# LayerNorm statistics brought to row form by one transposing product and a DRAM round trip, with a new order of the side work

## What was changed

Groups "R" are gone for chunks 2, 1 and 0, and with them their `dg` and `rowev`. In their place stand two groups "T". One multiplies the statistics of chunk 2 (12 columns), the other those of chunks 1 and 0 together (24 columns), by a 128x128 unit matrix, so that tokens come to lie along the free axis. ScalarE copies the 12 or 24 rows of 128 values to `TR` (`tev`), three DMAs store them to DRAM (`rwst`), and one DMA for each chunk loads them from there to all 128 partitions of `ROWS` (`rwld`). `xu` waits for that load. The attention list starts three slots later; the starts and spacings in slots of the normalisations (`PROD`), of the sums for Wv (`d_unit`, `wcomb`, `wlod`) and of some loads are new, and `blo` of the last group "B" of a chunk is placed at a fixed slot rather than in the list of side work.

```diff
     if _J == 3:
-        GROUPS.append(("K", 0, 0))
+        GROUPS += [("T", 1, 0), ("K", 0, 0)]
     GROUPS.append(("C", _J, 0))
-    if _J == 3:
-        GROUPS += [("R", 2, _r) for _r in range(3)]
     for _i in range(ND):
...
             GROUPS.append(("S", 4 * _J + _jj, _c))
-        if (_J, _c) == (1, 1):
-            GROUPS += [("R", 0, _r) for _r in range(3)]
     if _J == 3:
-        GROUPS += [("R", 1, _r) for _r in range(3)]
+        GROUPS.append(("T", 2, 0))
 _vg = [("V", _u, _jj) for _u in range(14) for _jj in range(4)]
...
         return [0.5] * ND
-    if kind == "R":
-        return [4.0]
+    if kind == "T":
+        return [1.0]
     if kind in ("X", "Z"):
...

-ASTART = 0
+ASTART = 3
 AMID = 700
...
     _q, _r = divmod(_p, 8)
-    PROD[_p] = (0, gend("R", 2, 2) + 3 + 19 * _r, gend("R", 1, 2) + 4 + 25 * _r, gend("R", 0, 2) + 4 + 14 * _r)[_q]
+    PROD[_p] = (0, gend("T", 1, 0) + 14 + 18 * _r, gend("T", 2, 0) + 14 + 24 * _r, 526 + 14 * _r)[_q]

 EXP0 = (gend("X", 0, 0) + 12) // 16 * 16 + 8.5
-WV0 = gend("B", 0, 7) + 4
+WV0 = max(gend("B", 0, 7) + 4, PROD[31] + 28 + 34 * 3 + 36)

...
         return max(PROD[23] + 26, 372) + 38 * n
-    return PROD[31] + 26 + 27 * (n - 4)
+    return PROD[31] + 28 + 34 * (n - 4)

...
         t = GEND[q] + 2
-        if kind == "R":
-            if b == 0 and a < 2:
-                extra.append((max(GEND[q - 1] - 7, PROD[15] + 10 if a == 1 else 513), "dg", a))
-        elif kind == "B":
-            extra.append((t + 2, "blo", (a, b)))
+        if kind == "B":
+            if b == 7:
+                dve.append((t + 1.5, "blo", (a, b)))
+            else:
+                extra.append((t + 2, "blo", (a, b)))
         elif kind == "S":
...
     for kt in range(4):
-        t = WV0 + 42 * kt
-        sp.append((t - (1 if kt == 0 else 30), "wvld", kt))
+        t = WV0 + 40 * kt
+        sp.append((WV0 - 1 if kt < 2 else t - 26, "wvld", kt))
         for i in range(7):
-            extra.append((t + 8 + 4.5 * i, ("wcomb", "wlod")[i % 2], 4 * kt + i // 2 if i % 2 == 0 else 3 * kt + i // 2))
+            extra.append((t + 10 + 5 * i, *(("wcomb", 4 * kt + i) if i < 4 else ("wlod", 3 * kt + i - 4))))
         for i in range(3):
-            act.append((t + 4 + 2 * i, "whd", 3 * kt + i))
+            act.append((t + 26 + 2 * i, "whd", 3 * kt + i))
     extra.append((gend("S", 3, 3) + 40, "bvd", 0))
...
             sp.append((t + 6.5, "dst", 4 * n + i))
-        t = max(d_unit(n) - 6, at["dcomb", 4 * n - 1] + 6.7 if n % 4 else 0)
+        t = max(d_unit(n) - 11, at["dcomb", 4 * n - 1] + 6.7 if n % 4 else 0)
         if n % 4 == 0:
...
     for l, (u, kind, i) in enumerate(VLOADS):
-        if l == 0:
-            t = at["wcomb", 15] + 8
-        elif l < 4:
-            t = at["wcomb", 15] + 8 + l
+        if l < 4:
+            t = at["wlod", 11] + 6 + l
         else:
...

+    rst_at = {}
     for p, t in PROD.items():
-        sp.append((t - 5, "xtld", p))
+        sp.append((t - 12 if p < 18 else max(t - 12, rst_at[p - 2] + 2.5), "xtld", p))
         t = at["xn", p]
...
             sp.append((r + 2, "rst", p))
+            rst_at[p] = r + 2
         t = max(t + 8, at["col", p] + 1.5, r + 1.5)
...
             act.append((t, "rbev", 0))
-        elif kind == "R":
-            act.append((t, "rowev", (a, b)))
+        elif kind == "T":
+            act.append((t, "tev", a))
+            sp.append((t + 1, "rwst", a))
+            sp.append((t + 3, "rwld", 3 - a))
         elif kind == "B":
...
             dve.append((at["smax", (3, 3)] + 1, "mx", 0))
-            pool.append((at["smax", (3, 3)] + 2, "gmax", 0))
+            pool.append((at["smax", (3, 3)] + 5, "gmax", 0))
             act.append((t, "negm", 0))
...
                 act.append((t, "oz", b))
-                t0 = max(t, SLOT2[3 * NF, b] + 1) + 3
+                t0 = max(t, SLOT2[3 * NF, b] + 1) + 3 + 8 * b
                 (dve if b % 2 == 0 else pool).append((t0, "o0add", b))
...
             act.append((t + 1.5, "sqrt", 4 + s // 9))
+    sp.append((517, "rwld", 0))
     sp.append((gend("S", 3, 3) + 7, "bvld", 0))
...
     hP_h = dram("hP", [NSG, 128, 2, CW], BF16, "Internal")
+    hR_h = dram("hR", [3, 16, 128], F32, "Internal")
     hN_h = dram("hN", [2, ND, 128, CW], F32, "Internal")
...
     NA = small("NA", [128, 16])
-    MR = small("MR", [128, 3, 16])
+    MR = [small(f"MR{i}", [128, 3, n]) for i, n in enumerate((4, 4, 8))]
     PRD = small("PRD", [128, 8])
...
     HXR = [small(f"HXR{i}", [128, CW]) for i in range(2)]
+    TR = sb("TR", off[0] - 2048, [24, 128], F32)
     ACQ = [sb("ACQ0", ST_AT, [128, D], F32), sb("ACQ1", off[0] - 4096, [128, D], F32)]
...
     d_sld, d_pst, d_p = ring("d_sld", 4), ring("d_pst", 4), ring("d_p", 8)
+    d_rst, d_rld = sem("d_rst"), d_cst
+    CST_LANDED, ROWS_3 = 16, 3
     d_wv, d_hf, d_hx = ring("d_wv", 2), ring("d_hf", 5), ring("d_hx", 2)
...
                 w.wait_ge(a_rc, 2)
-            elif kind == "R":
-                w.wait_ge(a_row, n_row(a, b))
+            elif kind == "T":
+                w.wait_ge(a_row, ROWS_3 + a)
             elif kind == "B":
...
                 att_free(q)
-                if kind == "R":
-                    row(a, b, ps).then_inc(p_a, 1)
+                if kind == "T":
+                    cols = STATS[a]
+                    rows = 3 * (cols.stop - cols.start)
+                    w.wait_ge(v_st, 15 * (a + 1))
+                    w.wait_ge(d_cst, 16)
+                    tensor.matmul(ps[0:rows, 0:128], MR[a][:].rearrange("p r t -> p (r t)"), EYE, start=True, stop=True).then_inc(p_a, 1)
                     yield
...
         def rowev(c, r):
-            if c == 3:
-                ps = PB[7]
-                w.wait_ge(p_row, r + 1)
-            else:
-                q = GIDX["R", c, r]
-                ps = PB[att_bank(q)]
-                w.wait_ge(p_a, q + 1)
-            scalar.activation(ROWS[c][:, r, :], ps[:], AF.Copy).then_inc(a_row, 1)
+            w.wait_ge(p_row, r + 1)
+            scalar.activation(ROWS[c][:, r, :], PB[7][:], AF.Copy).then_inc(a_row, 1)
+
+        def tev(i):
+            q, rows = GIDX["T", i, 0], 3 * (STATS[i].stop - STATS[i].start)
+            w.wait_ge(p_a, q + 1)
+            w.wait_ge(d_rst, 48 * (i - 1))
+            scalar.activation(TR[0:rows, :], PB[att_bank(q)][0:rows, 0:128], AF.Copy).then_inc(a_row, 1)

...
                 hh(i)
-            elif name == "rowev":
-                rowev(*i)
+            elif name == "tev":
+                tev(i)
             elif name == "sqrt":
...
             mean, var, ve, sq, na = MV[:, cols, 0], MV[:, cols, 1], VE[:, cols], SQ[:, cols], NA[:, cols]
-            r1, r2 = MR[:, 1, cols], MR[:, 2, cols]
+            r1, r2 = MR[i][:, 1, :], MR[i][:, 2, :]
             w.wait_ge(v_st, 15 * i + s)
...
             elif s == 1:
-                ins = vector.tensor_copy(MR[:, 0, cols], mean)
+                ins = vector.tensor_copy(MR[i][:, 0, :], mean)
             elif s == 2:
...
             w.wait_ge(d_cst, 16)
-            if c == 1:
-                w.wait_ge(g_hs, 16)
-            elif c == 0:
-                w.wait_ge(a_cq[0], NF)
-                w.wait_ge(a_cq[1], NF)
-            w.wait_ge(v_st, 15 * (1 if c == 3 else 2 if c == 2 else 3))
+            w.wait_ge(v_st, 15)
             for r in range(3):
...
                 vector.tensor_tensor(rows, EYE.unsqueeze(1).broadcast_to([128, 4, 128]),
-                                     MR[:, r, 4 * c:4 * c + 4].unsqueeze(2).broadcast_to([128, 4, 128]),
+                                     MR[0][:, r, :].unsqueeze(2).broadcast_to([128, 4, 128]),
                                      ALU.mult).then_inc(v_dg, 1)
...
                 w.wait_ge(d_xt[p % 2], 16 * (p // 2 - 3))
-            w.wait_ge(a_row, n_row(c, 2))
+            if c == 3:
+                w.wait_ge(a_row, 3)
+            else:
+                w.wait_ge(d_rld, CST_LANDED + 16 * (3 - c))
             w.wait_ge(a_xh, p - 1)
...
         n_lo(15)
-        dg(2)

...
                 stats(*i)
-            elif name == "dg":
-                dg(i)
             elif name == "blo":
...

+        def rwst(i):
+            cols = STATS[i]
+            n = cols.stop - cols.start
+            w.wait_ge(a_row, ROWS_3 + i)
+            for r in range(3):
+                sync.dma_start(out=hR_h[r, cols, :], in_=TR[r * n:r * n + n, :]).then_inc(d_rst, 16)
+
+        def rwld(c):
+            w.wait_ge(d_rst, 48 if c == 2 else 96)
+            if c == 2:
+                w.wait_ge(p_n, 16)
+            elif c == 1:
+                w.wait_ge(g_hs, 16)
+                w.wait_ge(v_xn, 16)
+            else:
+                w.wait_ge(a_cq[0], NF)
+                w.wait_ge(a_cq[1], NF)
+            src = hR_h[:, 4 * c:4 * c + 4, :].rearrange("r t p -> r (t p)")
+            sync.dma_start(out=ROWS[c][:], in_=src.partition_broadcast(128)).then_inc(d_rld, 16)
+
         def xnst(p):
...
                 xnst(i)
```

(4 more changed lines are left out.)

## What the kernel has to compute

```python
xn = (x - mean(x)) / sqrt(var(x) + 1e-5)           # over the last axis

# attention: one softmax over the whole causal score matrix of a batch entry
q, k, v = xn @ Wq + bq, xn @ Wk + bk, xn @ Wv + bv
s = where(causal, (q @ k.T) / 32, -1e30)
w = exp(s - max(s, all)) / sum(exp(s - max(s, all)), all)
att = w @ v

# FFN with its own LayerNorm of xn and its residual
h = layernorm(xn) * ln_gamma + ln_beta
w1, w2 = dequant(fc1_q, fc1_scales), dequant(fc2_q, fc2_scales)
ffn = xn + 0.5 * (silu(h @ w1 + fc1_bias) @ w2 + fc2_bias)

out = x + att + ffn
```

## Where the time went without the edit

| what | value |
|---|---|
| median time of 3 | 1726.55 us (1725.8 to 1727.39) |
| profiled execution | 1727.37 us; span of its slowest core 1725.5 us |
| spans of the 8 cores | 1716.2 to 1725.5 us |
| TensorE busy (matmul) | 1694.5 us, 98% of the span |
| VectorE busy | 1347.2 us, 78% |
| GpSimd busy | 1108.0 us, 64% |
| ScalarE busy | 940.9 us, 55% |
| chain that ended last | TensorE 93%, VectorE 3%, DMA 2% |

### Profiler output for the unedited kernel

One profiled execution on the slowest core, in us unless ns is written; L12 is line 12 of the kernel. 1 busy time (PEld: TensorE's weight loads), 2 busy tenths in 40 slices (PEclk: granted clock), 3 DMA queues, 4 the chain that ended last, 5 costly groups with the idle time before them and its releaser, 6 DMA issues.

```text
span 1725.5 us, 32231 instructions; the slowest of 8 cores (1716.2 to 1725.5 us)
## 1 busy us (share of the span) xinstructions
PE 1694.5 (98%) x7900; PEld 781.2 (45%) x7900; DVE 1347.2 (78%) x1892; ACT 940.9 (55%) x1473; POOL 1108.0 (64%) x903
## 2 busy tenths in 40 slices
PE   8999999999999999999999999999999999999998
PEld 3444445444444444445444444444445444444443
DVE  4867898887787998888886777877786877777676
ACT  2455577666665455555454388888545333333333
POOL 0444677777667698776676478878776555555555
PEclk8787999999999999999999999999999999999999
DMA  9245764556656553435436545655615543532223
GB/s 289 80 141 144 206 194 169 172 177 199 217 181 209 161 171 142 145 131 174 136 129 230 183 150 198 221 170 164 199 62 167 190 126 112 155 93 86 81 67 98
DMA packets 139281, 272.54 MB, mean 158 GB/s; under 512 B 16224, under 2 KB 23392, under 8 KB 139104
## 3 DMA queue, kind: packets, MB, share of 16 engines
q1 hardware_dynamic: 139104, 270.50, 48.6%
HBM read 186.55 MB, written 83.89 MB: 157 GB/s over the span
## 4 chain that ended last, share of the span: by engine, by line
PE 93%; DVE 3%; DMA 2%; issue 1%; ACT 1%; SPq 0%; DVEq 0%; POOL 0%; ACTq 0%; POOLq 0%
PE PB L792 12%; PE PB L801 12%; PE PB L793 12%; PE PB L803 12%; PE PB L924 10%; PE PB L876 9%; PE PB L863 9%; PE PB L906 8%; PE PB L715 4%; PE PB L709 1%; DMA XT<-xT 1%; PE PB L730 1%; DVE YP L1400 1%; DMA WS<-wqk 1%; DVE ACC L1417 0%
## 5 line engine op out<-in xcount | busy, mean ns | idle before, releaser
L1699 POOL TENSOR_TENSOR ACC<-ACC,TMP 128x512 f32<-128x512 f32 x510 | 665.6, 1307 | 419.7 <-ACT TMP L1056 389.5
L1400 DVE SCALAR_TENSOR_TENSOR YP<-PB,CST,YP 128x512 f32<-128x512 f32 x896 | 668.7, 746 | 165.5 <-PE PB L793 126.2
L1056 ACT ACTIVATE TMP<-PB,CST 128x512 f32<-128x512 f32 x494 | 338.1, 685 | 559.4 <-PE PB L803 557.7
L1417 DVE SCALAR_TENSOR_TENSOR ACC<-PB,CST,ACC 128x512 f32<-128x512 f32 x514 | 382.9, 746 | 135.2 <-PE PB L803 121.7
L801 PE MATMUL PB<-Y,Q 128*128 128x512 bf16 x1024 | 389.3, 380 | 7.4 <-DVE YP L1400 6.9
L792 PE MATMUL PB<-H,Q 128*128 128x512 bf16 x1024 | 391.0, 382 | 4.9 <-ACT TMP L1056 2.4
L793 PE MATMUL PB<-H,Q 128*128 128x512 bf16 x1024 | 390.8, 382 | 0.0
L803 PE MATMUL PB<-Y,Q 128*128 128x512 bf16 x1024 | 389.3, 380 | 1.1 <-POOL Y L1685 1.1
L876 PE MATMUL PB<-XC,BT 128*128 128x512 bf16 (+3 forms) x960 | 264.1, 348 | 1.6 <-DVE BT L1424 1.6
L924 PE MATMUL PB<-PP,VT 128*128 128x512 bf16 (+2 forms) x960 | 265.4, 347 | 0.0
L863 PE MATMUL PB<-XC,NW 128*128 128x512 bf16 x768 | 247.3, 384 | 0.0
(11 more groups left out here) (129 smaller groups left out, 1580.9 us busy)
## 6 DMA issues: line engine op xcount, KB each, us to landing
Q<-hq SPq DMA_DIRECT2D x192, 256.0 KB, 3.1
QST<-q SPq DMA_DIRECT2D x64, 512.0 KB, 5.3
hq<-Q SPq DMA_DIRECT2D x64, 256.0 KB, 2.8
VR<-hW SPq DMA_DIRECT2D x14, 1024.0 KB, 7.1
XNAT<-x SPq DMA_DIRECT2D x16, 512.0 KB, 7.2
hD<-DO SPq DMA_DIRECT2D x32, 256.0 KB, 2.3
VR<-hD SPq DMA_DIRECT2D x8, 1024.0 KB, 9.0
hS<-SOUT SPq DMA_DIRECT2D x28, 256.0 KB, 2.7
```

Source lines behind the costliest of these rows:

```text
L1056: scalar.activation(TMP[u % 4][:], PB[ffn_bank(n)][:], AF.Identity, scale=sc).then_inc(a_f2, 1)
L1400: vector.scalar_tensor_tensor(YP[K % 2][:], PB[ffn_bank(n)][:], S1[:, k * 8 + g:k * 8 + g + 1], YP[K % 2][:], ALU.mult, ALU.add).then_inc( ...
L1417: vector.scalar_tensor_tensor(ACC[:, g, :], PB[ffn_bank(n)][:], sc, ACC[:, g, :], ALU.mult, ALU.add).then_inc(v_f2, 1)
L1699: gpsimd.tensor_tensor(ACC[:, g, :], ACC[:, g, :], TMP[u % 4][:], ALU.add).then_inc(g_acc, 1)
```

## Expected

TensorE, busy 98% of the span, was taken to bound the kernel. Products net 7.8 us less plus 1 us gain from side work made about 8.5 us in all: 1718 us, between 1713 and 1725 us in 8 of 10 cases.

## Timing with the edit

The kernel now needs 0.68% more time.

The changed kernel was slower: 1736.0 and 1737.7 us beside a median of 1726.17 us for the kernel before, a ratio of 1.0068 with a 95% interval of 1.0038 to 1.0097. In a later comparison the same two kernels had medians of 1720.87 and 1710.35 us, a ratio of 1.0066 (1.0042 to 1.009). The levels of the two comparisons differ because some cores show a granted TensorE clock of 0.81 for about 160 us, mostly at the start, in some executions and not in others: a core of the kernel before took 1721.7 us with that stretch and 1704.6 us without it (medians).

The account below looks back on a forecast made before the run.

Parts of the forecast that it names:

- nine float32 row products: TensorE, three for each of chunks 2, 1 and 0: taking them off saves 8.3 us, all on the path.
- two small ones: TensorE, the two new products with a quarter of the columns: 0.25 us each, 0.5 us together; net 7.8 us less.
- The way through DRAM: VectorE's path: small store and 768 KB load take about 9 us, with 11.8 us before first use, just in time.
- the way to the other side: Rows some 6 us late, TensorE loses 3 to 4 us in three chunks: about 1728 us; slower by over 0.2%: 0.09.
- The new order of the side work: VectorE and ScalarE lists: may cost about as much as the 1 to 2 us regained; 1 us of gain counted.
- the old waits of TensorE for BT: 120 to 700 us: 1.6 us, with 5.7 us for YP; less side work should give back 1 to 2 us.

## Review

### Why the prediction was wrong

The forecast was 1718 us, about 8.5 us faster; the kernel became 0.7% slower. (A slot below is two FFN matmuls, some 0.84 us. A core "at the high clock" is one whose mean granted TensorE clock was 0.984 or more, and its times are medians.)

**What the products cost.** The prediction took nine float32 row products of 0.86 to 1.05 us off TensorE and put two small ones in, 7.8 us net. This is borne out in the main. A new product held TensorE for 0.32 or 0.33 us where 0.25 us was estimated, and where the clock is full a row product holds it for about 0.86 us in chunk 2 too, so that the net there is some 7.2 us. The traces show it as work that is gone: an estimate of TensorE's time from the first FFN matmul to the end, less its idle time and less what its busy time lost below full clock, gives 1564.5 to 1565.6 us for the kernel before with one load added and 1556.6 to 1558.4 us for the changed kernel and its variants (cores at the high clock with complete records). Of the span less arrived. When the changed kernel was rid of the stop described below and of the worst wait of its new order (rows of chunk 0 loaded 40 slots earlier, three side jobs moved), a core at the high clock took 1700.0 us against 1704.4 us before: 4.4 us less. What kept the rest is not shown; the waits of TensorE after 120 us add up to 10.1 to 16.2 us a core there and to 10.5 to 15.0 us in the kernel before.

**The way through DRAM was mis-sized, and this is the step that failed.** The prediction took about 9 us for store and load together, worked out from transfers of other kinds (a store of 256 KB in 2.8 us, a load of 1 MB in 7.1 us), found that this just fits, and so put nothing for it into the time. The load alone took 12.1 to 15.6 us on the slowest core, and for chunk 0 VectorE was ready for the rows 9.2 us after the load was issued, not 11.8 us. The load brings the same 6 KB to 128 partitions. A load of the same size and shape added to the kernel before took 16.3 us with equal rows and 8.4 us with rows of their own, so the source and not the byte count sets most of it.

**It was looked for at the wrong victim.** The prediction asked whether the rows arrive in time for VectorE, and named rows that come some 6 us late at three chunk starts as the way to the other side, at 1728 us. VectorE did stand for them, 6.6 to 12.1 us a core in all, 6.1 to 7.3 us of it at chunk 0. At the other two chunks, where it stood up to 3.3 us, TensorE's waits for VectorE's sums were 1.4 us at most. The loss came from what was queued behind the load. At slot 520, three slots after chunk 0's row load, SyncE's list has the load of an FFN weight tile (Q) whose buffer has just come free and which TensorE needs eight slots later. On the slowest core that load landed after 14.6 us, and TensorE stood 9.0 to 10.6 us on every core.

**The main cause of the slower time** is this load at this place: added alone to the kernel before, it stops TensorE for 9.7 to 12.0 us and costs 13.7 us of a core's span at the high clock, more than the 9.2 us by which the whole change is slower. The 13.7 us are about what the stop and the lower clock behind it come to: TensorE's granted clock fell to 0.50 while it stood and was back at 1.00 only 3 to 6 us after it ran again. On one core of the changed kernel, with 2.49 us of work at 0.50 and 5.00 us at 0.72, that cost a further 2.6 us. The Trainium skill ("TensorE: Matmul & The Clock Gate", section "Part 1: The HAM clock gate") says that an idle array is gated to 1.2 GHz. The trace agrees, with 0.50 in a stretch of 5 us in which TensorE did nothing. On the queue, what was issued just ahead of the row load on the slowest core (a load of x, XT) landed after 5.7 us; the store and the Q load issued behind it landed after 14.9 and 14.6 us, where the median of Q loads is 3.1 us. The Trainium skill ("DMA: Bandwidth & Descriptors", section "Queues, rings and completion order") says that each DMA engine consumes the descriptors of its ring in order. The trace agrees with that, in these landings.

**The new order of the side work was counted as 1 us of gain and was a loss.** It removed the old waits of TensorE for BT (1.6 us) and TMP (2.4 us), tiles that VectorE and ScalarE write, but added others: 4 to 7 us for YP, the FFN's sums on VectorE, near 660 us, because VectorE's next sum over chunks stood 8.4 us for data loaded too late for it; 2.7 to 3.0 us for SOUT, the scores that ScalarE copies out; and 2 to 5 us for YP near 940 us. Without the wait for Q, TensorE's waits after 120 us came to 12.9 to 16.3 us a core at the high clock, against 10.5 to 15.0 us before. With the rows loaded early and the order kept, a core took 1706.8 us, 6.8 us less than the changed kernel and still 2.2 us more than before, with 0.5 to 5.7 us of the wait for Q left in it. With three jobs moved as well it took 1700.0 us, another 6.8 us less. So the saving was there, and the row load and the new order together had taken it back.

### What to carry to other kernels

Before a small table goes through DRAM to all partitions, time that load itself: a load that repeats one source can take twice the time of one of equal size, and neither bytes nor similar loads tell it. Then look not only at who reads it but at which load stands next behind it in the queue and how many slots that one has; where a buffer comes free just before it is needed, issue nothing long ahead of its load. When work is taken off the bounding engine, read its waits again in the new order, since two or three of a few microseconds each can eat a saving of seven.

### What the runs showed of the hardware

- Reading the same 6 KB for 128 partitions took 15.1 to 16.8 us (768 KB), rows of their own at the same place 6.6 to 9.1 us, over the eight cores and with the same number of DMA packets. While such a load ran, the DMA engines were 87% busy and moved 108 GB/s (slowest core of the changed kernel, 545 to 555 us).
- SyncE itself was held up there: on core 5 of the changed kernel three issues of ACC loads took 8.76 us together, where an issue took about 0.4 us elsewhere.
- A granted clock of 0.81 held for about 160 us, mostly in the first stage and on pairs of neighbouring cores (0 and 1, 6 and 7 in the profile of the changed kernel), and on all eight cores in the profile of the kernel before. In the profiled execution of the changed kernel cores 4 and 5 had it behind the stop instead, from about 561 us. Other cores with the same stop did not, so what places it stays open.
